# Vision tower layer on 8 cores: S4D angles formed modulo one turn on TensorE, and LoRA applied to the activations

### What does this kernel compute?

```python
# S4D: x holds C; 128 channels of the kernel become 128 steps of the token axis, 64 states
dt = exp(log_dt); A = -exp(inv_A_real) + 1j * A_imag; dtA = A * dt[:, None]
Cc = B[None] * C * (exp(dtA) - 1) / A
h = 2 * real(einsum('chn,hnl->chl', Cc, exp(dtA[:, :, None] * arange(1024))))   # 16 x 128 x 1024
# attention: 32 query heads, 8 key heads of 128, rotary, causal
h = h + attention(layernorm(h)) @ wo.T
# FFN with 16 low-rank experts of rank 16, all applied
y = layernorm(h)
h = h + y @ W.T + bias + einsum('ebsr,eor,e->bso', einsum('bsd,erd->ebsr', y, A), Bf, coeffs * scales)
```

### Which lines change?

TensorE forms the angles. The rows of its operands are now pairs (part, state group) in four blocks of 32 partitions; each angle, in turns, is the sum of a high and a low product with the step numbers. The accumulation adds a large constant (`magic`) first, so that the sum in PSUM is rounded to whole turns, then takes the constant and the same products away with the opposite sign (`minus`), so that the remainder of the angle is left. ScalarE reads the sine's argument straight from PSUM. The order is: sines of the steps, sines of the rows (`waves`), then all exponentials. VectorE does both products of the left factor, their sum, and the row product; GpSimd keeps only small operations. A result chunk is 16 matmuls of one step each instead of 4 matmuls of four steps. LoRA is no longer folded: its two matrices are split like weight chunks, `lora_down` and `lora_up` are matmuls of the FFN, and the FFN's weights come in the weight stream.

```diff
-WARM = 12, 4
+WARM = 12
-NCHUNKS = FFN_CHUNK + A8
+LA_CHUNK, LB_CHUNK = FFN_CHUNK + 4, FFN_CHUNK + A8 + 2
+NCHUNKS = LB_CHUNK + 2
...
         @block.vector
-            link(v.tensor_tensor(ta.rearrange("q (s a) -> q s a", a=NA), vT[:].unsqueeze(2).broadcast_to([P, SEQ, NA]),
-                                 atab.unsqueeze(1).broadcast_to([P, SEQ, NA]), ALU.mult))
-            for k in range(NCHK + 1):
...
-                    v.tensor_scalar(r2[k % 4], tp[:, k, :], rowc[:, 0:1], MAGIC,
-                                    ALU.add, ALU.add).then_inc(rounded, 1)
...
-                    v.scalar_tensor_tensor(tp[:, k - 1, :], r2[(k - 1) % 4], MAGIC, tp[:, k - 1, :],
-                                           ALU.subtract, ALU.subtract).then_inc(turn_ready, 1)
...
+            exponential(dt[:], log_dt, e1[:, 0], e1[:, 1], e1[:, 2], e1i[:])
...
+            for r in range(2):
+                offset = offsets[:, r].unsqueeze(1).broadcast_to([P, NQ, N])
+                last = v.scalar_tensor_tensor(turn2[:, :, r], theta[:, 0:NQ], 1.0 / (2 * math.pi), offset, ALU.mult, ALU.add)
...
+            exponential(are[:].rearrange("q i n -> q (i n)"), decays[:].rearrange("q i n -> q (i n)"),
+                        e2[:, 0], e2[:, 1], e2[:, 2], e2i[:])
...
+            dve.wait_ge(job_read, QMAG_JOB + 2)
+            for i in range(2):
+                last = v.tensor_tensor(qsc[:, i], qsc[:, i], qmag[:], ALU.mult)
...
+            def left(k):
+                s = slice(k * CS, (k + 1) * CS)
+                dve.wait_ge(w_copied, 1)
+                tmp = lt2[:, k % 2].rearrange("q (s x) -> q s x", s=CS)
+                count(v.tensor_tensor(by_channel(lt[:, s]), per_step(1, s), per_channel(0, s), ALU.mult))
+                link(v.tensor_tensor(by_channel(tmp), per_step(0, s), per_channel(1, s), ALU.mult))
+                v.tensor_tensor(lt[:, s], lt[:, s], tmp, ALU.add).then_inc(lt_ready, 1)
+
+            def right(k):
+                dve.wait_ge(job_read, MAG_JOB + k + 1)
+                v.tensor_tensor(waves[:, k], mag[:, k % 3], waves[:, k], ALU.mult).then_inc(row_ready, 1)
+
+            for k in range(NCHK):
+                if k < LEFT_FIRST:
+                    left(k)
+            for k in range(NCHK):
+                right(k)
+                if k + LEFT_FIRST < NCHK:
+                    left(k + LEFT_FIRST)
...
         @block.gpsimd
-            for k in range(NCHK):
-                position_turns(k)
...
-                g.tensor_tensor(by_channel(tmp[:, k % 2, :]), per_step(qs, k), per_channel(1, k),
-                                ALU.mult).then_inc(tmp_ready, 1)
...
         @block.scalar
+            for n in range(4):
+                act.wait_ge(job_ready, n + 1)
+                a(q_part(qsc[:, n // 2], n % 2), q_bank(n), ACT.Sin,
+                  scale=TWO_PI_LOW if n >= 2 else -TWO_PI_LOW).then_inc(job_read, 1)
+            for k in range(NCHK):
+                n = ROW_JOB + k
+                act.wait_ge(job_ready, n + 1)
+                a(waves[:, k], pair_ps[n % NPAIR][:].rearrange("q z x -> q (z x)"), ACT.Sin,
+                  scale=TWO_PI_LOW).then_inc(job_read, 1)
+            act.wait_ge(rates_ready, 1)
+            a(t[:, 5, :], ar_s, ACT.Exp).then_inc(decay_ready, 1)
+            for n in range(QMAG_JOB, QMAG_JOB + 2):
+                act.wait_ge(job_ready, n + 1)
+                a(q_part(qmag[:], n % 2), q_bank(n), ACT.Exp).then_inc(job_read, 1)
...
+            for k in range(NCHK):
+                n = MAG_JOB + k
+                act.wait_ge(job_ready, n + 1)
+                if k >= 3:
+                    act.wait_ge(row_ready, k - 2)
+                a(mag[:, k % 3], pair_ps[n % NPAIR][:].rearrange("q z x -> q (z x)"), ACT.Exp).then_inc(job_read, 1)
...
         @block.tensor
+            def q_turns(n, cols):
...
+                for j in js:
+                    mm(ps[:, j % 2, :], magic[tile(j)], plus[tile(j), cols_p], start=True, stop=False)
+                for i in range(NQ):
+                    for j in js:
+                        mm(ps[:, j % 2, i * P:(i + 1) * P], turns[tile(j), i], plus[tile(j), cols], start=False, stop=False)
+                for j in js:
+                    mm(ps[:, j % 2, :], magic[tile(j)], minus[tile(j), cols_p], start=False, stop=False)
+                for i in range(NQ):
+                    for j in js:
+                        last = mm(ps[:, j % 2, i * P:(i + 1) * P], turns[tile(j), i], minus[tile(j), cols],
+                                  start=False, stop=(i == NQ - 1))
...
+            def row_turns(k):
...
+                for z, (j, i) in enumerate(groups(k)):
+                    mm(ps[:, z, :], magic[tile(j)], plus[tile(j), cols_p], start=True, stop=False)
+                for z, (j, i) in enumerate(groups(k)):
+                    mm(ps[:, z, :], turns[tile(j), i], plus[tile(j), cols_p], start=False, stop=False)
+                for z, (j, i) in enumerate(groups(k)):
+                    mm(ps[:, z, :], magic[tile(j)], minus[tile(j), cols_p], start=False, stop=False)
+                for z, (j, i) in enumerate(groups(k)):
+                    last = mm(ps[:, z, :], turns[tile(j), i], minus[tile(j), cols_p], start=False, stop=True)
...
+            def result(k):
+                pe.wait_ge(lt_ready, k + 1)
+                pe.wait_ge(row_ready, k + 1)
+                if k >= 2:
+                    pe.wait_ge(h_read, k - 1)
+                for gl in range(CG):
+                    for s4 in range(S4):
+                        sl = gl * S4 + s4
+                        last = mm(res_ps[k % 2][s4 * CA:(s4 + 1) * CA, gl * NP:(gl + 1) * NP],
+                                  lt[:, k * CS + sl, :], waves[:, k, sl * NP:(sl + 1) * NP], start=True, stop=True)
...
+            for n in range(4):
+                q_turns(n, cols_s if n < 2 else cols_c)
+            for k in range(NCHK):
+                row_turns(k)
+            pe.wait_ge(rates_ready, 1)
+            for n in range(QMAG_JOB, QMAG_JOB + 2):
+                q_rates(n)
+            turn_weights()
+            for k in range(NCHK):
+                row_rates(k)
+                if k >= RESULT_FROM:
+                    result(k - RESULT_FROM)
...
 def transformer(nc, ins, kept, h_dram, out_dram):
+            def lora_down():
+                pe.wait_ge(x_lo, 2 * 2 * BPC)
+                for i in range(2):
+                    slot = (LA_CHUNK + i) % NSPLIT
+                    split_done(pe, LA_CHUNK + i)
+                    for e in range(2):
+                        for j in range(4):
+                            er = slice(j * ER + e * P, j * ER + (e + 1) * P)
+                            last = three(proj_ps[:, e, 0:TOK], wh[:, slot, er], wl[:, slot, er],
+                                         xh[:, 4 * i + j, :], xl[:, 4 * i + j, :], i == 0 and j == 0, i == 1 and j == 3)
+                    last.then_inc(chunk_used, 1)
+
+            def lora_up():
+                pe.wait_ge(xa_lo, 1)
+                for b in range(BPC):
+                    for half in range(HALVES):
...
+                        for e in range(2):
...
+                            last = three(acc[:, b, half, :], xah[:, e, tokens(b)], xal[:, e, tokens(b)],
+                                         wh[:, slot, cols], wl[:, slot, cols], False, e == 1)
...
                 for part in range(2):
+                    if part == 1 and done is None:
+                        lora_down()
                     for b in range(BPC):
...
+                if done is None:
+                    lora_up()
```

More of the change, by code:

```diff
@@ L32 @@
 S4 = P // CA
-NG = SEQ // S4
 CG = 4
-NCHK = NG // CG
+NCHK = SEQ // (CG * S4)
 CS = CG * S4
 CE = CS * NP
[L38 to L52, removed]
-WARM = 12, 4
+NQ = 4
+NPAIR = 3
+STEP_COLS = BANK + 2 * P
+HEAD_COLS = NQ + 3 + 2 * NSTATE
+ROW_JOB = 4
+QMAG_JOB = ROW_JOB + NCHK
+MAG_JOB = QMAG_JOB + 2
+LEFT_FIRST = 3
+RESULT_FROM, COPY_FROM = 2, 3
+EARLY_LOADS = 6
+WARM = 12
 MAGIC = 12582912.0
@@ L158, in s4d_and_lora_fold @@
[L158 to L171, removed]
@@ new lines, in s4d @@
+        lt, lt2 = sb("lt", [P, SEQ, CA]), sb("lt2", [P, 2, CS * CA])
+        mag, waves = sb("mag", [P, 3, CE]), sb("waves", [P, NCHK, CE])
+        hx = sb("hx", [P, NCHK, CG * NP])
+        pair_ps = [ctx.enter_context(nc.psum_tensor(f"pair{i}", [P, 2, BANK], F32)) for i in range(NPAIR)]
+        res_ps = [ctx.enter_context(nc.psum_tensor(f"res{i}", [P, BANK], F32)) for i in range(2)]
+        turn_ps = res_ps[1]
+        in_head, in_decays, in_freqs, in_b, in_steps, in_ident, in_coef, in_lw = (
+            sem(f"in_{x}") for x in ("head", "decays", "freqs", "b", "steps", "ident", "coef", "lw"))
@@ L224, in own_blocks @@
[L224 to L228, removed]
+        log_dt, zcol, half_pi = head[:, 0:NQ + 1], head[:, NQ + 1:NQ + 2], head[:, NQ + 2:NQ + 3]
+        offsets = head[:, NQ + 3:NQ + 3 + 2 * N].rearrange("q (r n) -> q r n", n=N)
+        br, bi = bre_bim[:, 0], bre_bim[:, 1]
@@ L236, in _ @@
```

(154 more changed lines are left out.)

437 lines of the change are left out of this document (150 added, 287 removed).

### Where does the old version spend its time?

One profiled execution on the slowest core, in us unless ns is written; L12 is line 12 of the kernel. 1 busy time (PEld: TensorE's weight loads), 2 busy tenths in 40 slices (PEclk: granted clock), 3 DMA queues, 4 the chain that ended last, 5 costly groups with the idle time before them and its releaser, 6 DMA issues.

```text
span 419.8 us, 5510 instructions; the slowest of 8 cores (397.6 to 419.8 us)
## 1 busy us (share of the span) xinstructions
PE 374.9 (89%) x2013; PEld 314.4 (75%) x2013; DVE 292.7 (70%) x404; ACT 225.3 (54%) x427; POOL 129.6 (31%) x112
## 2 busy tenths in 40 slices
PE   5798148678699989999999999999999999998896
PEld 4453025453588989989989989989989989876685
DVE  6999999963742667656764865757847847679762
ACT  1469238446331667644663864746828728576230
POOL 4896856810700123201301301303203204112600
PEclk9899758778578888888888999999999999999899
DMA  7900000567999343361462462472463653300002
GB/s 167 286 3 0 1 0 13 150 88 165 221 246 309 116 171 112 124 240 54 150 209 93 136 236 82 151 251 67 167 219 100 162 190 124 128 2 0 2 0 100
DMA packets 19482, 52.84 MB, mean 126 GB/s; under 512 B 6272, under 2 KB 7296, under 8 KB 19072
## 3 DMA queue, kind: packets, MB, share of 16 engines
q1 hardware_dynamic: 18304, 48.30, 37.0%
q0 software_dynamic: 1152, 4.19, 5.2%
HBM read 50.39 MB, written 2.10 MB: 125 GB/s over the span
## 4 chain that ended last, share of the span: by engine, by line
PE 73%; DVE 8%; DMA 3%; issue 2%; POOL 1%; ACT 1%; DVEq 0%; POOLq 0%; SPq 0%
PE acc L785 11%; PE acc L786 11%; PE acc L787 11%; PE proj L786 10%; PE proj L787 10%; PE proj L785 10%; PE score L851 3%; DVE lt L403 3%; PE turn L860 2%; DMA h<-h_rows 2%; POOL tmp L480 1%; PE h_ps L627 1%; DVE t L370 1%; PE turn L785 1%; DMA h_rows<-magp 1%
## 5 line engine op out<-in xcount | busy, mean ns | idle before, releaser
L1092 DVE TENSOR_TENSOR wl<-raw,wh 128x1024 fp32r<-128x1024 f32 x80 | 96.4, 1221 | 17.2 <-ACT wh L949 16.8
L785 PE MATMUL proj<-xh,wh 128*128 128x256 f32 x320 | 95.6, 299 | 0.0
L949 ACT ACTIVATE wh<-raw 128x1024 fp32r<-128x1024 f32 x80 | 83.1, 1060 | 22.8 <-PE acc L787 21.5
L786 PE MATMUL proj<-xl,wh 128*128 128x256 f32 x320 | 93.2, 291 | 0.0
L787 PE MATMUL proj<-xh,wl 128*128 128x256 f32 x320 | 93.2, 291 | 0.0
L786 PEld LDWEIGHTS proj<-xl,wh 128*128 128x128 f32 x320 | 64.9, 203 | 0.3
L785 PEld LDWEIGHTS proj<-xh,wh 128*128 128x128 f32 x320 | 64.9, 203 | 0.3
L787 PEld LDWEIGHTS proj<-xh,wl 128*128 128x128 f32 x320 | 64.8, 202 | 0.0
L748 POOL TENSOR_TENSOR lora_b<-lora_b,sin 128x256 f32<-128x256 f32 x40 | 31.3, 783 | 87.6 <-ACT lora_b L992 87.5
L998 ACT ACTIVATE lora_b<-lora_b,stat 128x128 f32<-128x128 f32 x64 | 25.1, 393 | 56.7 <-DVE stat L1164 56.7
L753 POOL TENSOR_TENSOR lora_b<-lora_b,stat 128x512 f32<-128x512 f32 x16 | 16.6, 1040 | 125.0 <-DVE stat L1168 125.0
(11 more groups left out here) (174 smaller groups left out, 663.4 us busy)
## 6 DMA issues: line engine op xcount, KB each, us to landing
raw<-in_stream SPq DMA_DIRECT2D x80, 512.0 KB, 4.1
weff<-in_wt POOLq DMA_DIRECT2D x8, 512.0 KB, 15.6
lora_b<-in_lora_b SPq DMA_DIRECT2D x1, 1024.0 KB, 7.4
lora_a<-in_lora_a SPq DMA_DIRECT2D x1, 1024.0 KB, 10.6
h_rows<-magp SPq DMA_DIRECT2D x8, 128.0 KB, 3.0
h<-h_rows SPq DMA_DIRECT2D x8, 128.0 KB, 3.9
out<-h SPq DMA_DIRECT2D x3, 256.0 KB, 2.0
bias<-in_bias SPq DMA_DIRECT2D x1, 512.0 KB, 8.2
```

What stands on the lines that cost most here:

```text
L785: mm(out, wah, bh, start=start, stop=False)
L786: mm(out, wah, bl, start=False, stop=False)
L949: nc.scalar.activation(dst, src, ACT.Copy).then_inc(done, 1)
L1092: v.tensor_tensor(dst, src, hi.bitcast(F32), ALU.subtract).then_inc(done, 1)
```

### How fast was the old version?

| | before |
|---|---|
| time, median of 3 runs | 422.4 us |
| span of the profiled execution, slowest core | 419.8 us |
| spans of the 8 cores | 397.6 to 419.8 us |
| busy: PE, PEld, DVE, ACT, POOL | 374.9, 314.4, 292.7, 225.3, 129.6 us |
| HBM read, written | 50.39 MB, 2.10 MB |

### Faster or slower?

Change in run time: -7.7%.

The kernel takes 389.35 us, median of 4 runs (388.78 to 389.91), against 422.63 us before (4 runs, one more than in the table of the kernel before): 33 us less, a ratio of 0.923 with a 95% interval of 0.919 to 0.928. The profiled execution spans 387.0 us on its slowest core and 381.3 to 387.0 over the eight.

A forecast was written before the change was run, and what follows sets the result against it. Three stretches in series: the front, until h returns through memory, then attention and FFN, both bound by TensorE. Front 21 us less, FFN 12 more, waits some 2 back: -11, plus one for doubt, 412 us, range 400 to 424.

The forecast's parts named there:

- That the attention stays as it is: Attention, taken as bound by TensorE: the change was said to touch only the front and the FFN; no term given.
- That TensorE needs 24 us for twelve angle jobs: Front: eight row jobs of 1.84 us and four step jobs of 2.2, 24 us from 10 us on; sines end at 35.
- The steps after the sines: Front: exponentials 4.5 us, two VectorE products 4.6, eight chunks of about 3.1 (25), last result and copy 3; store near 72.
- That large GpSimd operations beside VectorE were a cost: Front: a left-factor sum takes 2.82 us with GpSimd working beside it; a same-size product with VectorE to itself takes 0.61.
- That the rounding passes and row angles held the front: Front: VectorE's path precedes the last result matmuls; removing its rounding and GpSimd's big multiplies contributes to 21 us less.
- The FFN's 12 us: FFN: low-rank products now on the path, 48 matmuls at about 0.13 us and 24 at 0.23: 12 us more.
- That waits of the new order give 2 us back, and the doubt of one: Whole kernel: new waits lose some 2 us of the gain, and one more us is added for doubt.
- The rival, TensorE at 0.43 us a matmul through the angle jobs: Front: sines end near 57 us, the front gains nothing, time 433 us; slower by over 1% was given 0.12.

### Why the prediction came out 23 us too high

**The main cause.** The 33 us are two gains of about the same size. Taking the LoRA folds away (the folds are matmuls that form the product of the two LoRA matrices) took away, above all, four groups of matmuls that ran at 94 to 103 us, just ahead of the attention's first matmuls. With them at full size, two to eight cores were granted a clock of 0.81 through much of the attention, in the traces until 227 to 259 us; each of 33 executions of the old kernel shows such cores. With those four alone cut to 32 of 128 rows, no core had that level, and the old kernel fell from 422.35 to 406.79 us: 15.6 us. With the 12 earlier folds cut instead it took 425.14 us. The other 17.4 us (406.8 to 389.35) are the work of the new front and FFN. Between the profile with those four cut and the profile after, the stretch up to the first value matmul is 29.4 us shorter (110.4 to 81.0), the attention the same (267.7 and 268.0), and the FFN 11.4 us longer (26.6 and 37.9).

**That the attention stays as it is: wrong, and the largest miss.** The prediction took the front and the FFN as the only stretches that change and put the attention's change at nothing. The attention's instructions were indeed untouched, but on the slowest core it went from 281.7 to 268.0 us by the clock: 13.7 of the 23 us. The profile before had told it: cores 0 and 1 had spans of 413.0 and 419.8 us with mean clocks near 0.89, six others 397.6 to 404.0 at 0.96. A time that is set by two cores at another clock can't be forecast from the path of one of them alone.

**That TensorE needs 24 us for twelve angle jobs: wrong, this is the mis-sized term.** A row job, the angles of one chunk of rows, was priced at 8 x 0.23 us, one matmul after the other. It takes 0.92 us. In TensorE's order of time after the change, the columns being start us, us, engine, line and operation, each pair of 32-row matmuls starts 0.23 us after the last pair:

```profile
20.37 0.39 PE L515 MATMUL pair<-plus,turns 32*128 32x512 f32 x2
20.59 0.39 PE L517 MATMUL pair<-minus,magic 32*128 32x512 f32 x2
20.83 0.39 PE L519 MATMUL pair<-minus,turns 32*128 32x512 f32 x2
20.94 0.50 PE L513 MATMUL pair<-plus,magic 32*128 32x512 f32 x2
```

Two matmuls on different blocks of 32 partitions, into different banks, share the time of one. The Trainium skill, TensorEngine Tiling (Array Packing), section Key Properties, says that tiles can load weights and multiply in parallel; the trace agrees, with 0.23 us for a pair. So the sines were bound by ScalarE (12 in 11.4 us), and ended at 27.3 us where 35 was forecast. Those 7.7 us are most of the 8.8 by which the last store came earlier than forecast (63.2 for 72). TensorE also started later than forecast, at 14.3 us instead of 10, behind a transfer that landed at 9.75 us and 4.5 us of warming matmuls.

**The steps after the sines: right.** From the last sine to the first left product 9.3 us (forecast 9.1, though put together otherwise: exponentials of 4.5 us were forecast, and there stand 1.6 us of ScalarE and 3.2 of small operations of VectorE); a chunk of VectorE's products 3.07 us (forecast 3.1); from the first left product to the last store 26.6 us (forecast 28). That large GpSimd operations beside VectorE were a cost is right as well, but smaller than the 2.82 us sums suggested: with one of the two left products put back on GpSimd, VectorE's other products went from 0.69 to 1.14 us and its sums from 0.69 to 0.99, and the kernel took 392.2 us, 2.9 more. That puts back only a part of GpSimd's work: in the old kernel the long sums ran beside GpSimd products of 3.3 us, and its eight sums took 14.3 us in all against 5.5 now. The Trainium skill, SBUF — State Buffer, section Who interferes with whom, says that a VectorE instruction with two inputs in SBUF contends with a GpSimd instruction that reads SBUF; the trace agrees.

**That the rounding passes and row angles held the front: right, but they are not all of it.** Left out of the old kernel alone, they brought 9.5 us of time (422.1 to 412.6) with two or more cores at 0.81 in either; the one execution of that kernel without such cores took 395.8, which is 11 us under the old kernel with its late folds cut (406.8). On a core at full clock the left factors were freed 13 us earlier. The left factors of the new kernel start 23 us earlier. The other 10 us weren't isolated; in the old trace the step angles, three VectorE passes of 4.0, 2.9 and 4.0 us, stand ahead of the row angles, and one small operation of VectorE took 4.4 us where its neighbours of that size took 0.3.

**The FFN's 12 us: right.** Measured 11.4 us at full clock; the 48 narrow matmuls take 0.12 us each, from 361.5 to 367.25 us, and the 24 wide ones 0.23. The splits and the new wait for the low-rank activations added nothing that shows.

**That waits of the new order give 2 us back, and the doubt of one: nothing of that was seen.**

**The rival, TensorE at 0.43 us a matmul through the angle jobs: it didn't come.** The granted clock was 1.00 from 10 to 20 us; it fell to 0.50 only after the angle jobs, where VectorE sets the pace.

### What carries over to other kernels?

Before pricing a change, set the cores side by side: if the slowest ones are those with a lower granted clock, find where the stretch at that clock begins, and ask what the change does to the work that runs there. Four small groups of full-size fp32 matmuls put ahead of a dense stretch, in time that looked free, cost 15.6 us. And price row-tiled matmuls by the pair: two on different 32-row blocks into different banks take the time of one.

### What did the runs show of the hardware?

The granted clock has a level of 0.81 beside 0.50 and 1.00. In the profiles of the kernel before and of its variants it was on cores 0 and 1, in a second profile of the same kernel on cores 2 and 3, without the accumulating transfers on cores 6 and 7, and with the first 12 folds thin on six of the eight (spans of 422.8, 417.4, 421.2, 418.2, 423.0 and 416.6 us, the others 406.2 and 399.1). By the mean clocks of the other executions it is on two to eight cores: in one of 424.8 us all eight cores of the kernel before lay between 0.885 and 0.898. It gave way to 0.50 after stretches in which TensorE was mostly idle and came back, and it ended although the matmuls went on as dense as before. From its onset to its end, these breaks included, it lasted about 160 us on every core that has it in a trace: 65.3 to 227.2 us on core 1 of the kernel before, 97.7 to 257.7 on core 2 in its second profile, 98.2 to 257.7 with the first 12 folds thin (core 6), and 86.2 to 246.2 without the row angles (core 0). The Trainium skill, TensorE: Matmul & The Clock Gate, Part 1, section Seeing it yourself, has a peak-current limiter that takes the whole die to 13/16 of the clock once three of its cores run dense matmuls, and holds it while the load lasts. The level agrees; but here two cores of a die had it and the other two didn't, it ended under load, and eight cores in the same dense attention did without it after the change.

The clock at which the value matmuls start does not decide it. In the first profile of the kernel before, core 1 had the level and started them at 0.50 (0.50 from 106 to 116 us), and core 3 started them at 1.00, stayed there from 81 to 370 us, and never had it. What stays open is why full-size folds bring the level on some cores and not on others that run the same folds at the same time, and whether the thin ones spare it by their smaller load or by the clock, which fell to 0.50 during them. Full-size matmuls alone are not enough: 32 of them put into the new front, at 1.00 for over 30 us, brought no such stretch in three of four executions, and the kernel before without its row angles had one execution in six without it.
